# One reduction and one group matmul in the second norm, and the own tile's tail transposed onto both halves of the partitions

### Which function is being tuned?

```python
x = x + _L0_conv_ref(_gn(x), router_w, router_b, fc1_w, fc1_b, fc2_w, fc2_b)
x = x + _L1_conv_ref(_gn(x), W1, b1, W2, b2)

def _L0_conv_ref(x, ...):            # 4 experts of 48 hidden units, the top 2 weighted
    logits = einsum('bsc,ec->bse', xt, router_w) + router_b
    topk_w, topk_idx = top_k(softmax(logits), 2)    # then normalised into combine
    hmid = gelu(einsum('bsc,ehc->bseh', xt, fc1_w) + fc1_b)
    out = einsum('bseh,ech->bsc', hmid * combine[..., None], fc2_w)
    return out + einsum('bse,ec->bsc', combine, fc2_b)

def _L1_conv_ref(x, W1, b1, W2, b2):  # the images are the time steps of two layers of spiking units
    s1 = lif_multistep(einsum('tbnd,hd->tbnh', x, W1) + b1)      # 768 units
    return lif_multistep(einsum('tbnh,dh->tbnd', s1, W2) + b2)   # 192 units
# lif: v = v + (x_t - v) / 2; spike = v >= 1; v = 0 where it spiked
```

### What was edited?

The sums of squares of all eight tiles are taken by one instruction in slot 0, where the second half's were taken before; the instruction in slot 8 is gone. `sums2` loses its dimension for the halves, and the matmul with ones is one instead of two that accumulate. The own tile's last 128 channels are transposed onto all 128 partitions, and the 64 tail channels then once more onto partitions 0 to 63, so that both halves of the partitions hold the tail. Main and tail share a tile, and the copy out of PSUM and the making of the high part are one instruction each in place of two. The tail's low part is computed on partitions 64 to 127 from operands on the same partitions. The mask's rows for the second copy of the tail are filled in.

```diff
-        sums2 = sb("sums2", [P, 2, 2, GROUPS])
+        sums2 = sb("sums2", [P, 2, GROUPS])
...
-        x1T_main = [sb(f"x1T_main{r}", [P, LONGEST, P]) for r in range(T_RING)]
-        x1T_tail = [sb(f"x1T_tail{r}", [TAIL, LONGEST, P]) for r in range(T_RING)]
-        x1n_hi = sb("x1n_hi", [P, LONGEST * P], F32R)
+        x1T = [sb(f"x1T{r}", [P, 2, LONGEST * P]) for r in range(T_RING)]
+        x1n = sb("x1n", [P, 2, LONGEST * P], F32R)
         x1n_lo = sb("x1n_lo", [P, LONGEST * P], F32R)
-        x1n_tail = sb("x1n_tail", [P, LONGEST * P], F32R)
...
-                for h in range(2):
-                    last = nc.tensor.matmul(misc_ps[:, 0:2 * GROUPS], ones[:],
-                                            sums2[:, h, :, :].rearrange("p k g -> p (k g)"), start=h == 0, stop=h == 1)
-                last.then_inc(gn2_done, 1)
+                nc.tensor.matmul(misc_ps[:, 0:2 * GROUPS], ones[:], sums2[:].rearrange("p k g -> p (k g)"),
+                                 start=True, stop=True).then_inc(gn2_done, 1)
...
                 nc.tensor.transpose(misc_ps[:, 0:P], x1[:, 0, 0:P], ident[:])
+                nc.tensor.transpose(misc_ps[:, P:2 * P], x1[:, 0, C - P:C], ident[:])
                 nc.tensor.transpose(misc_ps[0:TAIL, P:2 * P], x1[:, 0, P:C], ident[:]).then_inc(x1T_written, 1)
...
-                nc.scalar.activation(x1T_main[q % T_RING][:, n, :], misc_ps[:, 0:P], ACT.Identity)
-                nc.scalar.activation(x1T_tail[q % T_RING][:, n, :], misc_ps[0:TAIL, P:2 * P], ACT.Identity).then_inc(x1T_ready, 1)
+                nc.scalar.activation(x1T[q % T_RING][:, :, P * n:P * n + P],
+                                     misc_ps[:, 0:2 * P].rearrange("p (g q) -> p g q", g=2),
+                                     ACT.Identity).then_inc(x1T_ready, 1)
...
-                for g, values in enumerate((x1T_main[q % T_RING], x1T_tail[q % T_RING])):
-                    rows = values.shape[0]
-                    last = nc.scalar.activation(values[:, n, :], values[:, n, :], ACT.Identity,
-                                                bias=shift2[0:rows, g:g + 1], scale=rstd2[0:rows, g:g + 1])
+                for g in range(2):
+                    values = x1T[q % T_RING][:, g, P * n:P * n + P]
+                    last = nc.scalar.activation(values, values, ACT.Identity,
+                                                bias=shift2[:, g:g + 1], scale=rstd2[:, g:g + 1])
...
-                nc.scalar.activation(x1n_hi[:, 0:P * count], main, ACT.Identity)
-                nc.scalar.activation(x1n_tail[0:TAIL, 0:P * count], tail, ACT.Identity).then_inc(hi_ready, 1)
+                nc.scalar.activation(x1n[:, :, 0:P * count], x1T[q % T_RING][:, :, 0:P * count],
+                                     ACT.Identity).then_inc(hi_ready, 1)
...
-            def sums_of_squares(t, h):
+            def sums_of_squares(t):
 
-                dve.wait_ge(squared, 2 * t + h + 1)
+                dve.wait_ge(squared, 2 * t + 2)
                 dve.wait_ge(gn2_done, t)
-                tiles = slice(PAIRS * h, PAIRS * h + PAIRS)
-                nc.vector.tensor_reduce(sums2[:, h, 1, :], squares[:, tiles, :].rearrange("p j (g c) -> p g j c", g=GROUPS),
+                nc.vector.tensor_reduce(sums2[:, 1, :], squares[:].rearrange("p j (g c) -> p g j c", g=GROUPS),
                                         AX.XY, ALU.add)
...
-                nc.vector.tensor_tensor(x1n_lo[:, cols], main, x1n_hi[:, cols].bitcast(F32), ALU.subtract)
-                nc.vector.tensor_tensor(x1n_tail[TAIL:P, cols], tail, x1n_tail[0:TAIL, cols].bitcast(F32),
-                                        ALU.subtract).then_inc(lo_ready, 1)
+                values = x1T[q % T_RING]
+                nc.vector.tensor_tensor(x1n_lo[:, cols], values[:, 0, cols], x1n[:, 0, cols].bitcast(F32), ALU.subtract)
+                nc.vector.tensor_tensor(x1n[TAIL:P, 1, cols], values[TAIL:P, 1, cols],
+                                        x1n[TAIL:P, 1, cols].bitcast(F32), ALU.subtract).then_inc(lo_ready, 1)
...
                     if slot == 0 and summed:
-                        sums_of_squares(s, 1)
+                        sums_of_squares(s)
                         sums_of_values(s)
...
-                    if slot == 8 and added:
-                        sums_of_squares(t, 0)
...
+    mask[C:] = mask[P:C]
```

More of the change, by code:

```diff
@@ L415, in lif1 @@
                 tokens = slice(0, P * count)
-                hi, lo, tail = x1n_hi[:, tokens], x1n_lo[:, tokens], x1n_tail[:, tokens]
+                hi, lo, tail = x1n[:, 0, tokens], x1n_lo[:, tokens], x1n[:, 1, tokens]
                 terms = ((w1_hi, hi), (w1_lo, hi), (w1_hi, lo), (w1_tail_hi, tail), (w1_tail_lo, tail))
@@ L558, in high @@
                 act.wait_ge(lif1_done, units_before[q])
-                main = x1T_main[q % T_RING][:, 0:count, :].rearrange("p n q -> p (n q)")
-                tail = x1T_tail[q % T_RING][:, 0:count, :].rearrange("p n q -> p (n q)")
-                nc.scalar.activation(x1n_hi[:, 0:P * count], main, ACT.Identity)
-                nc.scalar.activation(x1n_tail[0:TAIL, 0:P * count], tail, ACT.Identity).then_inc(hi_ready, 1)
+                nc.scalar.activation(x1n[:, :, 0:P * count], x1T[q % T_RING][:, :, 0:P * count],
+                                     ACT.Identity).then_inc(hi_ready, 1)
             def potential_inputs(q, unit):
@@ L679, in sums_of_values @@
                 dve.wait_ge(halves_ready, t + 1)
-                nc.vector.tensor_reduce(sums2[:, 0, 0, :], halves[:, 0:2, :].rearrange("p j (g c) -> p g j c", g=GROUPS),
+                nc.vector.tensor_reduce(sums2[:, 0, :], halves[:, 0:2, :].rearrange("p j (g c) -> p g j c", g=GROUPS),
                                         AX.XY, ALU.add).then_inc(sums_ready, 1)
@@ L711, in low @@
                 dve.wait_ge(hi_ready, q + 1)
-                main = x1T_main[q % T_RING][:].rearrange("p n q -> p (n q)")[:, cols]
-                tail = x1T_tail[q % T_RING][:].rearrange("p n q -> p (n q)")[:, cols]
-                nc.vector.tensor_tensor(x1n_lo[:, cols], main, x1n_hi[:, cols].bitcast(F32), ALU.subtract)
-                nc.vector.tensor_tensor(x1n_tail[TAIL:P, cols], tail, x1n_tail[0:TAIL, cols].bitcast(F32),
-                                        ALU.subtract).then_inc(lo_ready, 1)
+                values = x1T[q % T_RING]
+                nc.vector.tensor_tensor(x1n_lo[:, cols], values[:, 0, cols], x1n[:, 0, cols].bitcast(F32), ALU.subtract)
+                nc.vector.tensor_tensor(x1n[TAIL:P, 1, cols], values[TAIL:P, 1, cols],
+                                        x1n[TAIL:P, 1, cols].bitcast(F32), ALU.subtract).then_inc(lo_ready, 1)
             def compare_logits(i):
@@ L929, in _ @@
             nc.gpsimd.memset(minus_half[:], -0.5)
-            for place in (sums2, v2, beats, v1):
+            for place in (v2, beats, v1):
                 last = nc.gpsimd.memset(place[:], 0.0)
```

### What did one profiled run look like?

The page is one execution under the profiler, slowest core; times in us unless marked ns, Lnnn a source line. Parts: engine busy times, 40 slices in busy tenths (PEclk is TensorE's granted clock), DMA queues, the critical chain, the costliest instruction groups (busy, mean ns, idle before and its releaser), DMA issues.

```text
span 587.6 us, 11937 instructions; the slowest of 8 cores (578.6 to 587.6 us)
## 1 busy us (share of the span) xinstructions
PE 556.7 (95%) x3614; PEld 536.3 (91%) x3614; DVE 530.1 (90%) x1735; ACT 369.2 (63%) x976; POOL 314.3 (53%) x492
## 2 busy tenths in 40 slices
PE   6689999999999999999999999999999999999985
PEld 6688999998999999998999999899999999899884
DVE  6558899999999999999999999999999999979865
ACT  2457765766667575776757576676757577675621
POOL 1237744666545456665545566654546666455410
PEclk8989999999999999999999999999999999999968
DMA  8923333332233343312334343323434331111000
GB/s 211 235 60 109 109 107 109 122 108 89 42 101 122 109 122 108 118 55 73 107 108 123 108 122 90 85 60 105 121 109 122 109 108 52 30 57 69 0 8 21
DMA packets 15739, 56.15 MB, mean 96 GB/s; under 512 B 2743, under 2 KB 8252, under 8 KB 12604
## 3 DMA queue, kind: packets, MB, share of 16 engines
q1 hardware_dynamic: 15676, 55.40, 33.0%
HBM read 52.25 MB, written 3.15 MB: 94 GB/s over the span
## 4 chain that ended last, share of the span: by engine, by line
PE 39%; DVE 21%; POOL 19%; issue 9%; ACT 3%; SPq 3%; POOLq 3%; DMA 3%; DVEq 0%; ACTq 0%
POOL mixed L963 11%; PE f_ps L336 7%; PE f_ps L338 7%; PE f_ps L376 7%; PE lif_ps L421 6%; DVE bn L633 6%; PE f_ps L377 5%; POOL halves L974 4%; POOL halves L977 3%; DMA xT<-x_cols 3%; POOLq L927 3%; PE f_ps L421 2%; SPq L307 2%; DVE v L807 1%; PE lif_ps L436 1%
## 5 line engine op out<-in xcount | busy, mean ns | idle before, releaser
L963 POOL TENSOR_TENSOR mixed<-gelu,mixed 128x192 f32<-128x192 f32 x256 | 137.4, 569 | 25.6 <-DVE mixed L777 25.6
L336 PE MATMUL f_ps<-fc_w,xT 96*128 96x196 f32 x512 | 128.5, 332 | 5.7 <-ACT gelu L507 3.7
L376 PE MATMUL f_ps<-fc_main,hT_main 128*128 128x192 f32 x512 | 129.3, 334 | 1.7 <-ACT hT_tail L523 0.3
L338 PE MATMUL f_ps<-fc_w,xT 97*128 97x196 f32 x512 | 127.9, 330 | 0.0
L947 POOL TENSOR_TENSOR rstd<-var,minus_half 128x2 f32<-128x2 f32 x32 | 22.4, 701 | 194.0 <-DVE var L707 194.0
L377 PE MATMUL f_ps<-fc_tail,hT_tail 68*128 68x192 f32 x512 | 125.2, 325 | 0.0
L336 PEld LDWEIGHTS f_ps<-fc_w,xT 96*128 96x128 f32 x512 | 91.1, 191 | 7.0 <-ACT gelu L507 4.6
L338 PEld LDWEIGHTS f_ps<-fc_w,xT 97*128 97x128 f32 x512 | 91.7, 190 | 0.0
L376 PEld LDWEIGHTS f_ps<-fc_main,hT_main 128*128 128x128 f32 x512 | 84.4, 189 | 6.9 <-issue 4.9
L377 PEld LDWEIGHTS f_ps<-fc_tail,hT_tail 68*128 68x128 f32 x512 | 90.4, 190 | 0.0
L633 DVE BATCH_NORM_STATS2 bn<-xT 96x6 f32<-96x512 f32 x128 | 79.9, 675 | 9.4 <-DMA xT<-x_cols 9.4
(11 more groups left out here) (105 smaller groups left out, 1140.5 us busy)
## 6 DMA issues: line engine op xcount, KB each, us to landing
xT<-x_cols SPq DMA_DIRECT2D x32, 768.0 KB, 7.3
xs<-x_rows SPq DMA_DIRECT2D x32, 768.0 KB, 4.7
out<-result SPq DMA_DIRECT2D x32, 96.0 KB, 4.3
w_raw<-w_t SPq DMA_DIRECT2D x1, 576.0 KB
u<-w_t SPq DMA_DIRECT2D x1, 384.0 KB
u<-w_t SPq DMA_DIRECT2D x2, 192.0 KB
fc_w<-fc_cat SPq DMA_DIRECT2D x2, 73.5 KB
fc_main<-fc_rows SPq DMA_DIRECT2D x1, 96.0 KB
```

The costliest lines, as they stand in the source:

```text
L336: nc.tensor.matmul(f1_out[p % 2][:, a, :], cols[0:CUT, 0, tile], fc1_w[0:CUT, 0, :], start=True, stop=False)
L338: last = nc.tensor.matmul(f1_out[p % 2][:, a, :], cols[:, 1, tile], fc1_w[:, 1, :], start=False, stop=True)
L376: nc.tensor.matmul(f2_out[p % 2][:, a, :], hT_main[:, tile], fc2_main[:], start=True, stop=False)
L963: last = nc.gpsimd.tensor_tensor(mixed[i % 2][:, j, 0:C].rearrange("p (e u) -> p e u", e=E), gelu[i % 2][:, j, :].rearrange("p (e u) -> p ...
```

### How long did it take before?

| | |
|---|---|
| time, median of 3 | 588.52 us (588.14 to 589.91) |
| the profiled execution's own time | 589.44 us |
| its span, slowest core | 587.6 us (cores 578.6 to 587.6) |
| TensorE matmul busy | 556.7 us (95%) |
| VectorE busy | 530.1 us (90%) |
| ScalarE busy | 369.2 us (63%) |
| GpSimd busy | 314.3 us (53%) |
| VectorE idle for GpSimd's halves, before the sum of values | 5.6 us in 16 waits |
| TensorE idle for the first norm's statistics | 7.5 us in 15 waits |

### What did the forecast say?

A loop through VectorE, GpSimd and TensorE was taken to set the pace, with little slack on TensorE or VectorE; 16 pairs at 0.1 to 0.2 us plus 0.4 us at the end gave 586.0 us, range 583.0 to 589.5 us.

### What happened to the run time?

The kernel needs nearly the same time, 0.32% more.

| | before | after |
|---|---|---|
| time, median of 20 | 588.19 us | 589.61 us |
| ratio to before | | 1.0032, 95% interval 1.0016 to 1.0048 |
| profiled span, slowest core | 587.6 us | 589.3 us |
| TensorE matmul busy | 556.7 us | 553.7 us |
| VectorE busy | 530.1 us | 530.0 us |

The kernel became slower by 0.3%. The forecast was 586.0 us, with a range that ended at 589.5 us. TensorE's busy time fell by 3 us, and that of GpSimd, whose work was not changed but for one memset of 0.2 us at the start that is gone, rose by 2.7 us.

The account below looks back on a forecast made before the run.

Parts of the forecast that it names:

- 2 to 3.5 us less: Whole kernel: 16 pairs of images at 0.1 to 0.2 us each, plus 0.4 us at the end, giving 586.0 us.
- one reduction of 1,536 elements would take about 1.73 us: VectorE's squares: one reduction instead of two taking 1.81 us, 0.08 us less per image, some 2.6 us in all.
- the tail's subtraction would fall from 1,130 to about 450 ns: VectorE's low parts: operands on the same partitions save 0.7 us for each of 15 groups.
- The 10 us of VectorE time: Tail subtraction's saving over 15 groups, 0.7 us each; much of it was expected to turn into waiting.
- the group matmul would be shorter: TensorE: four records become two, 0.2 us less per image; at the end its 0.66 us should lose half.
- TensorE's busy time fell by 3 us, as forecast: TensorE: shorter group matmul less 0.11 us for the extra transpose, some 3 us less in 32 images, only partly kept.
- the first layer would start earlier: TensorE's first layer: starts 0.1 to 0.2 us earlier per group, when the low parts are ready sooner.
- The way by which the time might rise instead: After images without low parts: VectorE waits 0.4 us for second squares in 16 pairs, giving 592 us; chance of slower 0.10.
- the 0.1 to 0.2 us less for each pair of images: Loop through the images: the saving expected in each of 16 pairs, besides 0.4 us at the end.

### Why was the prediction wrong?

The step that decided the outcome was the sum, "2 to 3.5 us less": it counted only the work that the change removes, and put at nothing what moves up when an instruction is taken out.

The main cause of the slowdown: by taking the reduction of the first half of the squares out of slot 8, the change let VectorE's next instruction start 0.86 us earlier against GpSimd (1.54 us behind the start of GpSimd's halves instead of 2.40 us). That instruction is the spiking layer's potentials (0.5 v + u, two inputs in SBUF), and it now runs into GpSimd's sums of tiles and holds them up. The two first sums took 2.95 us where they took 2.56 us, the last 1.00 us where it took 1.14 us, and the norm's sums behind them came 0.25 us later in every second image from image 3 to image 27. The steady part of the kernel, from the first to the last start of GpSimd's last sum of an image, grew from 511.3 to 515.3 us (medians of the cores). Moving that one reduction, and nothing else, gave a steady part of 515.2 us and a ratio to the kernel before of 1.0058 (1.0029 to 1.0087). Putting a copy with a single SBUF input in place of these potentials in the kernel after, at the same place and of the same length, gave a steady part of 511.8 us and a time of 586.31 us, a ratio to the kernel before of 0.9976 (0.9950 to 1.0003).

This fits the Trainium skill, page "SBUF — State Buffer", section "Who interferes with whom": a VectorE instruction with two SBUF inputs contends with a GpSimd instruction that reads SBUF, and the one that is second is blocked until the first lets go. The traces agree on who is held up and nearly in size. After the change the records of the potentials and of GpSimd's sum overlap by 0.53 us, and GpSimd lost 0.39 us; before it they overlapped the last sum by 0.28 us and cost it 0.14 us. Full blocking for the whole record would cost some 0.14 us more each time.

Point by point:

- That one reduction of 1,536 elements would take about 1.73 us was right: 1,752 ns. What it saves on VectorE is worth nothing at this place, since the sum behind it is released by GpSimd's halves.
- That the tail's subtraction would fall from 1,130 to about 450 ns, once its operands lay on the same partitions, failed as well, and by the largest term. It took 1,131 ns. The partitions were never the cost: in the kernel before, the same shifted subtraction of 128 columns took 0.28 us when GpSimd was idle, and 1.12 us when GpSimd's last sum had started 0.02 us ahead of it; it waits for GpSimd. The 10 us of VectorE time that the forecast counted, and expected mostly to turn into waiting, were never saved.
- That the group matmul would be shorter was right: its records fell from 17.9 to 10.8 us in all, and in the chain at the end it took 0.43 us in place of 0.66 us. TensorE's busy time fell by 3 us, as forecast, but partly by chance: with only the reductions and the group matmul changed it fell by 8.8 us, with only the tail changed by 0.3 us, and each total includes the end of one execution, where the granted clocks differed. None of it shortened the steady part, which was 511.8 us with only the tail changed and 515.0 us with only the reductions and the group matmul changed, against 511.3 us before.
- That the first layer would start earlier because the low parts were ready sooner failed with the subtraction: the two that make the low parts still take 0.41 us and 1.13 us, one behind the other.
- The way by which the time might rise instead was placed right and explained wrongly. It was to be VectorE's wait for the second squares after images without low parts, 0.4 us in each of 16 pairs. The wait was there, 1.5 us in all in the profiled execution, but when the half-reduction was moved with no such wait in the trace the steady part was as long, 515.2 us.
- The sum of 2 to 3.5 us less was therefore wrong in its main term, the 0.1 to 0.2 us less for each pair of images: the pairs took 0.25 to 0.28 us more. What it left out is what the removed instruction did for the order: it kept a two-input instruction out of GpSimd's way.

The lines behind the point on the subtraction (start us, us, instruction), kernel before:

```profile
557.88 1.00 POOL L977 TENSOR_TENSOR halves<-halves 128x384 f32<-128x384 f32 x1
557.90 1.12 DVE L715 TENSOR_TENSOR x1n_tail<-x1T_tail,x1n_tail 64x128 fp32r<-64x128 f32 x1
...
570.99 0.28 DVE L715 TENSOR_TENSOR x1n_tail<-x1T_tail,x1n_tail 64x128 fp32r<-64x128 f32 x1
```

and kernel after, behind an image with low parts:

```profile
311.33 2.47 POOL L966 TENSOR_TENSOR halves<-x 128x384 f32<-128x384 f32 x2
...
311.80 1.13 DVE L709 TENSOR_TENSOR x1n<-x1T,x1n 64x256 fp32r<-64x256 f32 x1
```

The first of these two sums took 1.32 us and ended at 312.65 us, and the subtraction ended 0.28 us later.

The time grew by less than the steady part, 1.4 us by the medians against 3.9 us. In the profiled executions 1.7 us were given back at the end, 28.3 us before and 26.6 us after from the last sum of the halves on, by the cores' medians, with the granted clock of TensorE between 0.5 and 1.0 there on different cores. The rest lies between the cores: the median core's span grew from 582.2 to 586.0 us, that of the slowest, which sets the time, from 587.6 to 589.3 us. With only the tail's transposes and copies changed no core's clock fell below 1.0 between 562 and 570 us, the end took 25.2 us, and the kernel 585.87 us. That this gain belongs to the tail's edit is shown by its 11 runs (ratio 0.9957, 0.9930 to 0.9984); that it comes from the clock at the end rests on one trace of each kernel. Why so little of it is left in the whole change stays open: the two parts alone, 1.0050 and 0.9957, would make 1.0007 together, and the whole measured 1.0032, with intervals that still allow both.

### What carries over to other kernels?

Before an instruction is removed or moved, look at what then moves up behind it, and at what GpSimd is doing at that moment: a VectorE instruction with two SBUF inputs and a GpSimd instruction that reads SBUF pay for each other, even where no semaphore ties them. An instruction that takes more than twice its neighbour's time at equal width is first checked against GpSimd's timeline, and only then against its own operands. And where the totals hide a small steady loss behind a variable start and end, measure from the first to the last start of one instruction of the loop: here that gave 3.9 us, where the cores of one kernel lie 0.8 to 2.8 us apart, and the ends 0.4 to 3.7 us.

### What did the runs show of the hardware?

- Which of the two engines is held up depends on who comes first. With GpSimd's sum 0.02 us ahead, a subtraction of 0.28 us took 1.12 us on VectorE. With VectorE's potentials running as GpSimd came to its next sum, GpSimd lost 0.39 us and VectorE nothing (0.55 us).
- The hold seems to end a little before the record does: potentials that began at 329.20 us, 0.16 us before GpSimd's second halves ended at 326.80 + 2.56 = 329.36 us, took 0.58 us, only 0.03 us more than their usual 0.55 us.
- A reduction with one SBUF input was not lengthened by GpSimd, nor did it lengthen it: 538 ns for 384 elements inside the halves, which kept their 2.56 us.
- Partitions 0 to 63 read and 64 to 127 written cost VectorE nothing against the same partitions: 1,130 and 1,131 ns beside GpSimd, and 284 ns for 128 columns at the shortest before, 289 ns after.
